# The output stores of a recurrent-and-experts block divided between two DMA queues

## The chip, the cores and the metric

The kernel runs on one NeuronCore of a Trainium2 chip. A core has five engines with instruction streams of their own: TensorE (PE, matmuls; PEld is its weight load), VectorE (DVE), ScalarE (ACT), GpSimd (POOL) and SyncE (SP), which computes nothing and issues transfers. They meet through semaphores. Data is moved between DRAM and the on-chip memory (128 partitions) by 16 DMA engines; here SP, ACT and POOL issue transfers, and each of them has a DMA queue of its own (q1 is SP's and q10 ACT's in the profile). The metric is the device time of one execution in microseconds (us), lower is better.

## The reference, cut to what matters

```python
x = x + _L0_cond_ref(x, cond, Wx, Wh, b)       # tanh recurrence over T = 32 steps
x = x + _L1_cond_ref(x, cond, Wx, Wh, b)       # a second tanh recurrence
x = x + _L2_cond_ref(x, cond, ...)             # 4 gated experts and a shared one, gelu between two matmuls
x = x + _L3_cond_ref(x, cond, weight)          # modulated matmul, demodulated:
#   ys = y * scale
#   d  = rsqrt(einsum('bi,io->bo', ys * ys, weight * weight) + EPS)
#   out = einsum('bsi,io->bso', Efou * ys[:, None, :], weight) * d[:, None, :]
return x                                       # (32 batch, 32 steps, 128) float32: 0.52 MB
```

## The kernel before, in words

All 1024 tokens (32 batch rows times 32 time steps) are worked on at once. Inside the core the tokens are ordered by time step, then batch row, so a tile of 128 tokens holds 4 time steps of all 32 batch rows, and there are 8 tiles. The two recurrences run first, on TensorE and ScalarE, with the first expert units filled in beside them. Then the units of the experts follow (12 units, `UNITS`, 4 blocks of hidden columns each): TensorE computes a block's hidden values, ScalarE applies gelu, VectorE splits the result into a high and a low part, TensorE multiplies down. Their weighted sum with the residual stands in `mix`, features by tokens.

The last layer is done in three groups of tiles, `GROUPS` (line 42): tiles 0 to 3, 4 and 5, and 6 and 7. For each, TensorE multiplies the tokens by the last weight and transposes the residual back to tokens by features, and VectorE multiplies by the demodulation (`o_mm`, line 598) and adds the residual (`o_sb`, line 603). The addition is one instruction for a whole group in groups 0 and 1 and one for each tile in the last; each adds 1 to the semaphore `last_add`, which thus reaches 1 when tiles 0 to 3 stand in `o_sb`, 2 when 4 and 5 do, 3 with tile 6 and 4 with tile 7.

The stores carry `o_sb` to DRAM. One store moves one tile: 128 partitions of 128 floats, that is 128 rows of 512 bytes, 64 KB. On the DRAM side its access pattern has three steps, set by line 225:

```python
out_tiles = out.rearrange("b (k t) d -> t b k d", t=TPT)
```

With TPT = 4 the view of a tile, `out_tiles[:, :, k, :]`, is 4 time steps by 32 batch rows by 128 floats: its outermost dimension is 4. On the chip's side the same tile is 128 partitions. Before, SP issues seven of the eight stores (lines 244 to 247), each group's as soon as `last_add` allows it, and ACT issues the eighth, tile 7 (lines 366 to 368), after all its other work. SP then waits on `stored`, which every store raises by 16 when it has landed (line 248), and with that the program ends.

The order on each engine is the order of the program; no scheduler changes it. The weights are loaded at the start by the same SP queue, in transfers whose outermost dimension is 128 on both sides (lines 241 to 243).

Of the kernel before, what the change touches and what calls it, by code (L numbers as in the profile page):

```python
# [7 lines left out]
P = 128  # L8
NB = H // P
HEAD, WRIST = T // 3, 2 * (T // 3)  # L10
TILES = N // P
TPT = P // B
# [29 lines left out]
GROUPS = [(0, 4, 8, 12), (4, 6, 9, 7), (6, 8, 10, 1)]  # L42
# [26 lines left out]
def build(nc, x, cond, wx0, wh0, b0, wx1, wh1, b1, gate_w, gate_b, time_w, time_b,  # L69
# [4 lines left out]
    with ctx:  # L74
        def sb(name, shape, dt=f32):
            return ctx.enter_context(nc.sbuf_tensor(name, shape, dt))

        def sem(name):
            return ctx.enter_context(nc.semaphore(name))
# [29 lines left out]
        LAST_TILE = GROUPS[-1][0]  # L109
# [3 lines left out]
        o_sb = sb("o_sb", [P, TILES, D])  # L113
# [31 lines left out]
        def rnn_view(layer, t):  # L145

            group = t // G
            bank = hid_ps[3] if layer == 0 and group in (1, 3) else hid_ps[2] if layer == 1 and group == 1 else rnn_ps[layer]
            return bank[:, 0:G * B].rearrange("p (s b) -> p s b", s=G)
# [28 lines left out]
        last_ps, last_mul, last_add, stored = sem("last_ps"), sem("last_mul"), sem("last_add"), sem("stored")  # L178


        def block(n):
            e, t0, t1 = UNITS[n // NB]
            return e, n % NB, t0 * B, (t1 - t0) * B
# [11 lines left out]
        def plain(k):  # L195
            return k < PLAIN or k >= LAST * NB

        def gelu_out(k, n):
            return hid[:, k % HB, 0:n] if k < PSUM_FROM or plain(k) else hid_ps[k % HPS][:, 0:n]

        def xT_chunks(t):
            return sum(1 for k0, _, _, _ in X_CHUNKS if k0 * TPT < t)

        def slot(s):
            k, half = (s - FILL0) // 2, (s - FILL0) % 2
            return (k if s >= FILL0 and half == 0 and k < BLOCKS else None,
                    k - AHEAD if half == 1 and 0 <= k - AHEAD < BLOCKS else None)

        def unit_end(s):
            down = slot(s)[1]  # L210
            return down // NB if down is not None and down % NB == NB - 1 else None
# [13 lines left out]
        out_tiles = out.rearrange("b (k t) d -> t b k d", t=TPT)  # L225


        @blk.sync
        def _(sp):
            sp.dma_start(x_tok[:, 0, :], x_tiles[:, :, 0, :]).then_inc(x_first_in, 16)  # L230
            sp.dma_start(wh0_sb[:], wh0).then_inc(wh0_in, 16)
            sp.dma_start(x_tok[:, 1, :], x_tiles[:, :, 1, :]).then_inc(x_next_in, 16)
            for i in range(TPT):
                sp.dma_start(x_tok[i * B:(i + 1) * B, 2:TILES, :], x_tiles[i, :, 2:TILES, :]).then_inc(x_rest_in, 16)
            sp.dma_start(wx1_sb[:], wx1).then_inc(wx1_in, 16)
            sp.dma_start(wh1_sb[:], wh1).then_inc(wh1_in, 16)
            sp.dma_start(bias_list[0:E * NB, :], eb1.rearrange("e (j d) -> (e j) d", j=NB)).then_inc(list_in, 16)
            sp.dma_start(bias_list[E * NB:(E + 1) * NB, :], sb1.rearrange("(j d) -> j d", j=NB)).then_inc(list_in, 16)
            sp.dma_start(bias_list[(E + 1) * NB:(E + 1) * NB + E, :], eb2).then_inc(list_in, 16)
            sp.dma_start(bias_list[NROWS - 1:NROWS, :], sb2.rearrange("(a d) -> a d", a=1)).then_inc(list_in, 16)  # L240
            for e in WEIGHT_ORDER:
                sp.dma_start(up_raw[:, e, :], up_src[e]).then_inc(up_in[e], 16)
                sp.dma_start(dn_raw[:, e, :, :], dn_src[e].rearrange("(j p) d -> p j d", p=P)).then_inc(dn_in[e], 16)
            for g, (k0, k1, _, _) in enumerate(GROUPS):
                sp.wait_ge(last_add, g + 1)
                for k in range(k0, k1 if g < len(GROUPS) - 1 else k0 + 1):
                    sp.dma_start(out_tiles[:, :, k, :], o_sb[:, k, :]).then_inc(stored, 16)
            sp.wait_ge(stored, 16 * TILES)


        @blk.gpsimd
        def _(pool):
# [23 lines left out]
            def add_unit(u, weighted):  # L276
                _, t0, t1 = UNITS[u]
                cols = slice(t0 * B, t1 * B)

                pool.wait_ge(mix_init, sum(1 for v in shared_units if UNITS[v][1] < t1))  # L280
                nc.gpsimd.tensor_tensor(mix[:, cols], mix[:, cols], weighted, ALU.add).then_inc(mix_step, 1)
                done[0] += 1
                pool.wait_ge(mix_step, done[0])
# [27 lines left out]
        @blk.scalar  # L311
        def _(act):
            act.dma_start(cond_tok[0:B, :], cond).then_inc(cond_in, 16)
            for layer, vec in enumerate((b0, b1)):
                act.dma_start(cond_tok[B + layer:B + layer + 1, :], vec.rearrange("(a d) -> a d", a=1)).then_inc(cond_in, 16)
            nc.scalar.preload_act_table_set("gelu_apprx_tanh_and_others")

            def recurrent(s):
                if s < T:
                    act.wait_ge(pre1_ready, s + 1)  # L320
                    nc.scalar.activation(h1[:, s + 1, :], rnn_view(0, s)[:, s % G, :], ACT.Tanh, bias=rnn_bias[0]).then_inc(tanh1_done, 1)  # L321
                t = s - LAG
                if t >= 0:
                    act.wait_ge(pre2_ready, t + 1)
                    nc.scalar.activation(h2[:, t + 1, :], rnn_view(1, t)[:, t % G, :], ACT.Tanh, bias=rnn_bias[1]).then_inc(tanh2_done, 1)  # L325

            def gelu(k):
                e, j, _, n = block(k)
                act.wait_ge(hid_mm, k + 1)
                if HB <= k < PSUM_FROM:  # L330
                    if k - HB < PLAIN:
                        act.wait_ge(down_done, k - HB + 1)
                    else:
                        act.wait_ge(hid_ready, k - HB - PLAIN + 1)
                nc.scalar.activation(gelu_out(k, n), hid_ps[k % HPS][:, 0:n], ACT.Gelu_apprx_tanh,  # L335
                                     bias=bias_col[:, e * NB + j:e * NB + j + 1]).then_inc(hid_act, 1)
                if k >= PSUM_FROM and not plain(k):
                    act.wait_ge(hid_act, k + 1)
                    act.wait_ge(down_done, k - HB + 1)
                    nc.scalar.activation(hid_hi[:, k % HB, 0:n], gelu_out(k, n), ACT.Identity).then_inc(hid_top_act, 1)  # L340

            def early_unit(u):
                e, t0, t1 = UNITS[u]
                n = (t1 - t0) * B
                act.wait_ge(down_done, (u + 1) * NB)
                nc.scalar.activation(y_sb[:, early_units.index(u), 0:n], y_ps[u % 2][:, 0:n], ACT.Identity,
                                     bias=bias_col[:, (E + 1) * NB + e:(E + 1) * NB + e + 1]).then_inc(y_out, 1)

            act.wait_ge(condT_ready, 1)
            for s in range(ALL_STEPS):  # L350
                if s < STEPS:
                    recurrent(s)
                if s == 0:
                    nc.scalar.activation(sig[:, 0, :], condT, ACT.Tanh, scale=0.5).then_inc(sig_tanh, 1)
                if s == FILL0:
                    act.wait_ge(bias_col_ready, 1)
                if LATE_GELU <= s - 1 < STEPS - 1 and slot(s - 1)[0] is not None:
                    gelu(slot(s - 1)[0])
                if slot(s)[0] is not None and not LATE_GELU <= s < STEPS - 1:
                    gelu(slot(s)[0])  # L360
                if unit_end(s) in early_units:
                    early_unit(unit_end(s))
                if s == GATE_LOGITS + 3:
                    act.wait_ge(z_ready, 1)
                    nc.scalar.activation(gt[:, 4, :], gt[:, 3, :], ACT.Tanh, scale=0.125).then_inc(z_tanh, 1)
            for i, k in enumerate(range(LAST_TILE + 1, TILES)):
                act.wait_ge(last_add, len(GROUPS) + 1 + i)
                act.dma_start(out_tiles[:, :, k, :], o_sb[:, k, :]).then_inc(stored, 16)

        @blk.vector  # L370
        def _(dve):
# [528 lines left out]
```

## Time and profile before

| | |
|---|---|
| median of three runs | 93.94 us (93.63, 93.94 and 100.49) |
| the profiled execution | 93.24 us |
| its span, first to last instruction | 91.3 us, so 1.9 us lie outside it |
| TensorE clock granted | 0.998 of full speed |
| busy in the span | PE 93%, PEld 77%, DVE 68%, ACT 64%, POOL 20% |
| moved by DMA | 4.14 MB, of which 0.52 MB are the output |

How to read the profile: the page gives for each engine the time in which it was busy, and in 40 slices of the span (2.28 us each) the tenths of the slice in which it was. The share of DMA is a mean over the core's 16 DMA engines and counts the times of all packets; where packets of one engine overlap, it can exceed 1. A packet is one contiguous run of bytes, here mostly 512 bytes, or the 4 bytes of a semaphore's increment. DMA-issuing instructions stand in the rows under the engine's queue (SPq, ACTq): their length is what the issue takes of that engine, not the transfer.

### The profile page before, as it was taken

How to read it: one execution, taken by the hardware profiler on the slowest of the kernel's cores; microseconds unless marked ns; L12 is line 12 of the kernel's file. 1: busy time of each engine (PE TensorE's matmuls, PEld its weight loads, DVE VectorE, ACT ScalarE, POOL GpSimd, SP SyncE). 2: the span in 40 equal slices, each digit the busy share in tenths (PEclk: the TensorE clock that was granted, in tenths of full speed). 3: DMA queues.
4: the chain of work that ended last, by engine and by line, in shares of the span. 5: the costliest groups of instructions: out<-in, count | busy, mean ns of one | idle time of the engine just before them, and what ended most of it. 6: DMA issues, size and time to landing. Idle time of an engine off the chain costs nothing.

```text
span 91.3 us, 1564 instructions
## 1 busy us (share of the span) xinstructions
PE 85.2 (93%) x497; PEld 70.6 (77%) x497; DVE 62.0 (68%) x163; ACT 58.8 (64%) x147; POOL 17.9 (20%) x31
## 2 busy tenths in 40 slices
PE   5999999999999999999999989999999999999900
PEld 1356889979999997898888766788888989999600
DVE  0022739977979799699996887683663848659820
ACT  0513456767677667565748999988988989933000
POOL 5870000000000000000000000099750313870000
PEclk9999999999999999999999999999999999999999
DMA  0584999600000000000000000000000000000221
GB/s 9 156 210 140 234 279 340 180 0 0 0 4 4 0 7 0 0 0 0 0 0 0 0 0 7 0 0 0 0 0 0 4 0 0 0 11 9 81 84 56
DMA packets 6246, 4.14 MB, mean 45 GB/s; under 512 B 515, under 2 KB 5566, under 8 KB 6238
## 3 DMA queue, kind: packets, MB, share of 16 engines
q1 hardware_dynamic: 5862, 3.82, 14.7%
q0 software_dynamic: 192, 0.14, 0.6%
q8 instruction: 4, 0.07, 0.3%
q10 hardware_dynamic: 184, 0.08, 0.3%
q14 instruction: 4, 0.03, 0.1%
HBM read 3.52 MB, written 0.52 MB: 44 GB/s over the span
## 4 chain that ended last, share of the span: by engine, by line
PE 74%; DVE 12%; issue 5%; ACT 3%; DVEq 0%
PE y_ps L668 8%; PE hid_ps L762 6%; PE y_ps L789 6%; PE y_ps L791 5%; PE rnn_ps L739 5%; PE y_ps L790 5%; PE rnn_ps L727 5%; PE hid_ps L763 5%; PE hid_ps L764 5%; PE y_ps L785 5%; PE hid_ps L760 5%; DVE hid_lo L490 4%; PE rnn_ps L716 3%; PE hid_ps L727 2%; DVE hid_hi L486 2%
## 5 line engine op out<-in xcount | busy, mean ns | idle before, releaser
L490 DVE TENSOR_TENSOR hid_lo<-hid_ps,hid_hi 128x512 fp32r<-128x512 f32 (+3 forms) x29 | 17.6, 607 | 9.7 <-ACT hid_hi L340 9.5
L335 ACT ACTIVATE hid_ps<-hid_ps,bias_col 128x512 f32<-128x512 f32 (+3 forms) x29 | 17.2, 594 | 2.5 <-PE hid_ps L764 1.1
L340 ACT ACTIVATE hid_hi<-hid_ps 128x512 fp32r<-128x512 f32 (+3 forms) x29 | 15.5, 533 | 0.9
L789 PE MATMUL y_ps<-hid_hi,dn_hi 128*128 128x512 f32 (+3 forms) x36 | 13.8, 382 | 0.2 <-DVE hid_lo L490 0.2
L762 PE MATMUL hid_ps<-x_hi,up_hi 128*128 128x512 f32 (+3 forms) x36 | 13.5, 375 | 0.0
L763 PE MATMUL hid_ps<-x_lo,up_hi 128*128 128x512 f32 (+3 forms) x36 | 12.9, 359 | 0.0
L764 PE MATMUL hid_ps<-x_hi,up_lo 128*128 128x512 f32 (+3 forms) x36 | 12.9, 359 | 0.0
L791 PE MATMUL y_ps<-hid_lo,dn_hi 128*128 128x512 f32 (+3 forms) x36 | 12.9, 359 | 0.0
L790 PE MATMUL y_ps<-hid_hi,dn_lo 128*128 128x512 f32 (+3 forms) x36 | 12.9, 359 | 0.0
L335 ACT ACTIVATE hid<-hid_ps,bias_col 128x128 f32<-128x128 f32 (+4 forms) x19 | 9.4, 496 | 4.7 <-PE hid_ps L760 2.9
L321 ACT ACTIVATE h<-rnn_ps,cond_col 128x32 f32<-128x32 f32 x24 | 6.8, 285 | 7.8 <-PE rnn_ps L727 7.8
L286 POOL TENSOR_TENSOR w_ys<-w_bc,ysT 128x32 f32<-128x32 f32 x1 | 0.3, 253 | 53.0 <-DVE w_bc L659 53.0
L739 PE MATMUL rnn_ps<-h,wh_sb 128*128 128x32 f32 x56 | 10.3, 265 | 0.0
L668 PE MATMUL y_ps<-warm_src 128*128 128x512 bf16 x23 | 9.2, 476 | 1.1 <-DVE warm_src L372 1.1
L325 ACT ACTIVATE h<-rnn_ps,cond_col 128x32 f32<-128x32 f32 x28 | 8.1, 288 | 2.1 <-PE rnn_ps L739 2.0
L727 PEld LDWEIGHTS rnn_ps<-h,wh_sb 128*128 128x128 f32 x48 | 7.6, 189 | 2.1 <-ACT h L321 1.3
L739 PEld LDWEIGHTS rnn_ps<-h,wh_sb 128*128 128x128 f32 x56 | 8.5, 190 | 0.7 <-ACT h L325 0.3
L727 PE MATMUL rnn_ps<-h,wh_sb 128*128 128x32 f32 x48 | 8.4, 256 | 0.2 <-ACT h L321 0.2
L789 PEld LDWEIGHTS y_ps<-hid_hi,dn_hi 128*128 128x128 f32 x36 | 6.8, 188 | 2.1 <-DVE hid_lo L490 0.6
L762 PEld LDWEIGHTS hid_ps<-x_hi,up_hi 128*128 128x128 f32 x36 | 6.8, 188 | 0.9
L764 PEld LDWEIGHTS hid_ps<-x_hi,up_lo 128*128 128x128 f32 x36 | 6.8, 188 | 0.9
L791 PEld LDWEIGHTS y_ps<-hid_lo,dn_hi 128*128 128x128 f32 x36 | 6.8, 188 | 0.9
(142 smaller groups left out, 146.2 us busy)
## 6 DMA issues: line engine op xcount, KB each, us to landing
up_raw<-in_L_cond_ew SPq DMA_DIRECT2D x4, 256.0 KB, 5.9
dn_raw<-in_L_cond_ew SPq DMA_DIRECT2D x4, 256.0 KB, 5.8
out<-o_sb SPq DMA_DIRECT2D x7, 64.0 KB
x_tok<-in_x SPq DMA_DIRECT2D x4, 96.0 KB, 2.9
up_raw<-in_L_cond_sw SPq DMA_DIRECT2D x1, 256.0 KB, 2.8
dn_raw<-in_L_cond_sw SPq DMA_DIRECT2D x1, 256.0 KB, 3.1
x_tok<-in_x SPq DMA_DIRECT2D x2, 64.0 KB
wh_sb<-in_L_cond_Wh SPq DMA_DIRECT2D x2, 64.0 KB, 3.0
```

The lines of the kernel that those rows point to most:

```text
L335: nc.scalar.activation(gelu_out(k, n), hid_ps[k % HPS][:, 0:n], ACT.Gelu_apprx_tanh, bias=bias_col[:, e * NB + j:e * NB + j + 1]).then_inc ...
L340: nc.scalar.activation(hid_hi[:, k % HB, 0:n], gelu_out(k, n), ACT.Identity).then_inc(hid_top_act, 1)
L490: nc.vector.tensor_tensor(hid_lo[:, k % HB, 0:n], gelu_out(k, n), hid_hi[:, k % HB, 0:n].bitcast(f32), ALU.subtract).then_inc(hid_ready, 1)
L668: nc.tensor.matmul(into[:].rearrange("p (r c) -> p r c", c=P), warm_src[:], warm_src[:].rearrange("p (r c) -> p r c", r=1).broadcast_to([P ...
L727: nc.tensor.matmul(rnn_view(0, t)[:, t % G, :], wh0_sb[:], h1[:, t, :], start=False, stop=True, skip_group_check=True).then_inc(pre1_ready, 1)
L739: nc.tensor.matmul(rnn_view(1, t)[:, t % G, :], wh1_sb[:], h2[:, t, :], start=False, stop=True, skip_group_check=True).then_inc(pre2_ready, 1)
L762: nc.tensor.matmul(o, up_hi[:, e, w], x2_hi[:, c0:c0 + n], start=True, stop=False)
L763: nc.tensor.matmul(o, up_hi[:, e, w], x2_lo[:, c0:c0 + n], start=False, stop=False)
L764: nc.tensor.matmul(o, up_lo[:, e, w], x2_hi[:, c0:c0 + n], start=False, stop=True).then_inc(hid_mm, 1)
L789: nc.tensor.matmul(o, dn_hi[:, e, j, :], h_hi, start=j == 0, stop=False)
L790: nc.tensor.matmul(o, dn_lo[:, e, j, :], h_hi, start=False, stop=False)
L791: last = nc.tensor.matmul(o, dn_hi[:, e, j, :], h_lo, start=False, stop=j == NB - 1)
```

## The change

In groups 0 and 1 SP issues the first half of the group's tiles (0 and 1, then 4) and ACT the second half (2 and 3, then 5). Tiles 6 and 7 are each stored by two transfers: SP moves partitions 0 to 63, which are time steps 0 and 1 of the tile, and ACT partitions 64 to 127, time steps 2 and 3. The final wait counts ten stores in place of eight: `stored` must reach 16 x (6 + 2 x 2). No instruction of PE, DVE or POOL is touched, nor any of ACT ahead of its first store.

```diff
             for g, (k0, k1, _, _) in enumerate(GROUPS):
                 sp.wait_ge(last_add, g + 1)
-                for k in range(k0, k1 if g < len(GROUPS) - 1 else k0 + 1):
-                    sp.dma_start(out_tiles[:, :, k, :], o_sb[:, k, :]).then_inc(stored, 16)
-            sp.wait_ge(stored, 16 * TILES)
+                if g < len(GROUPS) - 1:
+                    for k in range(k0, (k0 + k1) // 2):
+                        sp.dma_start(out_tiles[:, :, k, :], o_sb[:, k, :]).then_inc(stored, 16)
+                else:
+                    for i, k in enumerate(range(k0, k1)):
+                        sp.wait_ge(last_add, g + 1 + i)
+                        sp.dma_start(out_tiles[0:TPT // 2, :, k, :], o_sb[0:P // 2, k, :]).then_inc(stored, 16)
+            sp.wait_ge(stored, 16 * (LAST_TILE + 2 * (TILES - LAST_TILE)))
...
-            for i, k in enumerate(range(LAST_TILE + 1, TILES)):
-                act.wait_ge(last_add, len(GROUPS) + 1 + i)
-                act.dma_start(out_tiles[:, :, k, :], o_sb[:, k, :]).then_inc(stored, 16)
+            for g, (k0, k1, _, _) in enumerate(GROUPS[:-1]):
+                act.wait_ge(last_add, g + 1)
+                for k in range((k0 + k1) // 2, k1):
+                    act.dma_start(out_tiles[:, :, k, :], o_sb[:, k, :]).then_inc(stored, 16)
+            for i, k in enumerate(range(LAST_TILE, TILES)):
+                act.wait_ge(last_add, len(GROUPS) + i)
+                act.dma_start(out_tiles[TPT // 2:TPT, :, k, :], o_sb[P // 2:P, k, :]).then_inc(stored, 16)
```

On SP the end of the program, after the last weight load (`dn_raw`), changes as follows; the numbers after the names are the sizes of the access pattern on the DRAM side, outermost first.

```order
 L242 DMA up_raw<-in_L_cond_ew 128x512
 L243 DMA dn_raw<-in_L_cond_ew 128x4x128
-L247 DMA out<-o_sb 4x32x128 [waits last_add]
-L247 DMA out<-o_sb 4x32x128 x3
-L247 DMA out<-o_sb 4x32x128 [waits last_add]
-L247 DMA out<-o_sb 4x32x128
-L247 DMA out<-o_sb 4x32x128 [waits last_add]
+L248 DMA out<-o_sb 4x32x128 [waits last_add]
+L248 DMA out<-o_sb 4x32x128
+L248 DMA out<-o_sb 4x32x128 [waits last_add]
+L252 DMA out<-o_sb 2x32x128 [waits last_add] x2
 L74 UNCONDITIONAL_BRANCH [waits stored]
```

Seven stores became five, and the last two have an outermost dimension of 2 where it was 4.

On ACT, after its last gelu (`hid`, line 335), the program before ends so:

```order
L335 ACTIVATE hid<-hid_ps,bias_col 128x192 [waits hid_mm] x4
L368 DMA out<-o_sb 4x32x128 [waits last_add]
L74 UNCONDITIONAL_BRANCH
```

and the changed one so, where the gelu's line is 340:

```order
L340 ACTIVATE hid<-hid_ps,bias_col 128x192 [waits hid_mm] x4
L374 DMA out<-o_sb 4x32x128 [waits last_add]
L374 DMA out<-o_sb 4x32x128
L374 DMA out<-o_sb 4x32x128 [waits last_add]
L377 DMA out<-o_sb 2x32x128 [waits last_add] x2
L74 UNCONDITIONAL_BRANCH
```

One store became five, all behind ACT's last gelu, and again the last two are halves.

## Rows read from the trace of the kernel before

**Rows 1.** The page, busy tenths in 40 slices, and GB/s moved.

```profile
PE   5999999999999999999999989999999999999900
...
DMA  0584999600000000000000000000000000000221
GB/s 9 156 210 140 234 279 340 180 0 0 0 4 4 0 7 0 0 0 0 0 0 0 0 0 7 0 0 0 0 0 0 4 0 0 0 11 9 81 84 56
```

**Rows 2.** SP's waits from 82 us on: us in total, times, longest.

```profile
SPq L247 <- DVE o_sb L603: 70.7, 2, 69.7
SPq L74 <- DMA out<-o_sb: 3.1, 1, 3.1
```

**Rows 3.** Timeline of the end: start, length, engine, line, operation, [idle before].

```profile
82.18 0.69 DVE L603 TENSOR_TENSOR o_sb<-rnn_ps,o_mm 128x512 f32<-128x512 f32 x1
...
83.17 0.42 ACT L335 ACTIVATE hid<-hid_ps,bias_col 128x192 f32<-128x192 f32 x1 [0.26 <-PE hid_ps L760]
...
84.72 0.42 DVE L603 TENSOR_TENSOR o_sb<-rnn_ps,o_mm 128x256 f32<-128x256 f32 x1
...
86.97 0.49 DVE L603 TENSOR_TENSOR o_sb<-hid_ps,o_mm 128x128 f32<-128x128 f32 x2
87.29 0.54 SPq L247 DMA_DIRECT2D out<-o_sb  x1
87.49 0.66 ACTq L368 DMA_DIRECT2D out<-o_sb  x1
```

**Rows 4.** Instructions on `out`: duration ns min/median/max, first and last start.

```profile
L247 SPq DMA_DIRECT2D out<-o_sb x7: 537/537/601, 82.9 to 87.3; - x7
```

**Rows 5.** Windows: length, busy PE, PEld, DVE, ACT, POOL, PEclk, DMA share, GB/s.

```profile
83.90:84.20 0.30, 0.30 (x5) 0.30 (x3) 0.28 (x1) 0.00 (x0) 0.00 (x0) 1.00 0.03 9
84.20:84.40 0.20, 0.20 (x3) 0.20 (x2) 0.20 (x2) 0.00 (x0) 0.00 (x0) 1.00 0.19 44
84.40:85.00 0.60, 0.60 (x6) 0.60 (x5) 0.57 (x2) 0.00 (x0) 0.00 (x0) 1.00 0.29 85
85.00:89.00 4.00, 1.69 (x11) 1.07 (x9) 2.16 (x7) 0.00 (x0) 0.00 (x0) 1.00 0.28 82
89.00:89.40 0.40, 0.00 (x0) 0.00 (x0) 0.00 (x0) 0.00 (x0) 0.00 (x0) 1.00 0.29 86
...
90.20:90.50 0.30, 0.00 (x0) 0.00 (x0) 0.00 (x0) 0.00 (x0) 0.00 (x0) 1.00 0.29 87
90.50:90.70 0.20, 0.00 (x0) 0.00 (x0) 0.00 (x0) 0.00 (x0) 0.00 (x0) 1.00 0.06 15
```

**Rows 6.** Windows again, while weights are loaded.

```profile
14.00:15.00 1.00, 1.00 (x10) 0.94 (x9) 1.00 (x3) 0.58 (x3) 0.00 (x0) 1.00 1.13 348
```

**Rows 7.** DMA view of all stores, 84 to 90.7 us: packets, then queues.

```profile
DMA packets 1056, 0.52 MB, mean 78 GB/s; under 512 B 32, under 2 KB 1056, under 8 KB 1056
...
q1 hardware_dynamic: 924, 0.46, 23.6%
q10 hardware_dynamic: 132, 0.07, 3.3%
```

**Rows 8.** DMA view, 89.5 to 90.1 us: both queues, share of 16 engines last.

```profile
DMA packets 104, 0.05 MB, mean 86 GB/s; under 512 B 3, under 2 KB 104, under 8 KB 104
...
q10 hardware_dynamic: 55, 0.03, 15.5%
q1 hardware_dynamic: 49, 0.02, 13.2%
```

**Rows 9.** DMA view, 89.5 to 90.6 us, the end of both queues.

```profile
q10 hardware_dynamic: 129, 0.06, 19.5%
q1 hardware_dynamic: 52, 0.02, 7.6%
```

**Rows 10.** DMA view, 85 to 89 us: the queues with packets.

```profile
q1 hardware_dynamic: 663, 0.33, 28.4%
```

**Rows 11.** The chain that ended last, its final pieces: start, length, what.

```profile
86.97 0.29 DVE o_sb L603
```

## The prediction, made before the changed kernel was run

> **What bounds the kernel now.** I began with the page's slices. TensorE is busy up to slice 38 and empty in the last two, while the row of transfers, empty since the weights came in, wakes up in the last four [rows 1]. So the program ends in a stretch of about 4 us in which nothing computes. SP's waits name what it waits for there: after its last issue SP stands 3.1 us until stores have landed [rows 2]. The chain of work ends with the addition that makes the tiles of the last group [rows 11]; what follows it is stores alone. Tile 7 stands at 86.97 + 0.49 = 87.46 us [rows 3], and the span ends at 91.3, so 3.8 us lie behind the last arithmetic.
>
> Are those 3.8 us the latency of the last store, or a backlog? The windows decide it. From 84.4 us to 90.5 the stores move 82 to 87 GB/s at a DMA share of 0.28 to 0.29, without a slice in which it falls off, and both drop together between 90.5 and 90.7 [rows 5]. A tile of 65,536 bytes at 85 GB/s takes 0.77 us. SP issues one in 0.54 us [rows 4], and ACT one in 0.66 [rows 3]. Issue is thus quicker than movement, stores pile up, and the end is set by eight tiles moved one after another: 8 x 0.77 = 6.2 us by the rate, or about 6.4 us from first data (84.1 or 84.2) to last (90.6), that is 0.80 a tile with everything counted. **The bound of the tail is the movement of the stores, not their issue.**
>
> Why 85 GB/s and no more? While weights are loaded, the same SP queue moves 348 GB/s at a share of 1.13 [rows 6]; that is what 16 working engines look like here. The stores have 0.285 / 1.13 = 0.25 of that share and 85 / 348 = 0.24 of the rate. A quarter of 16 engines is four, and four is the outermost size of a store's pattern, where the loads' is 128. A second count agrees: the eight stores make 1056 packets, 32 of them under 512 bytes [rows 7]. Their data is 8 x 128 = 1024 packets, so each store has four small ones besides, and ACT's single store shows 132 = 128 + 4 [rows 7]. Four increments a store means that four engines report its end. So a store with 4 outermost rows runs on four engines, each at about 85 / 4 = 21 GB/s, and the loads' engines run at 348 / 16 = 22: an engine is at its own limit in both.
>
> **The change, part by part.**
>
> Issue divided (tiles 0, 1, 4 on SP; 2, 3, 5 on ACT). SP issues three whole tiles in place of six. ACT is free for it: its last gelu ends at 83.17 + 0.42 = 83.59 us [rows 3], 0.7 us after tiles 0 to 3 are ready, and nothing stands behind the stores on ACT. ACT's issues of tiles 2 and 3 run from 83.6 to about 84.9, and tile 5's from 85.2, after the second group's addition (84.72 + 0.42) [rows 3]. All this is earlier than the engines need it: tiles 0 and 1 keep them busy from 84.15 to 85.7. Does a second queue add rate? When ACT's tile 7 and SP's tile 6 were in motion together (55 and 49 packets) the rate was 86 GB/s [rows 8], and SP's queue alone had 82 [rows 5, 10]. The two share the same four engines. So this part is worth 0, and its cover is the backlog itself; if the backlog were gone, it would be worth the issues saved on SP.
>
> Halves of tiles 6 and 7. Four transfers of 32,768 bytes replace two of 65,536. Their outermost size is 2. The trace has no store of that shape, so I bound it. Below: a half on all 16 engines, as the loads run, 32,768 / 348 GB/s = 0.09 us. Above: a half on one engine, 32,768 / 21.4 = 1.53 us. The nearest row is the store itself, where 4 outermost rows gave 4 engines; I take 2 engines for 2 rows, 42.7 GB/s, 0.77 us for a half. The bytes are the same, but half as many engines carry them.
>
> What four halves take depends on whether SP's and ACT's use the same pair of engines. On the same pair, four halves in turn are 4 x 0.77 = 3.07 us where two tiles took 2 x 0.77 = 1.53: **+1.53 us**. With the overhead in 0.80 a tile it is +1.60. On two different pairs, two by two, they take 1.53: 0. I take the same pair, because two queues were seen on one set of engines: both queues together had 28.7% of the 16 [rows 8], SP's alone 28.4% [rows 10].
>
> A rule of the Trainium skill bears on that choice. "DMA: Bandwidth & Descriptors", in the section "Why a DMA increments its semaphore by 16 and not by 1", has a transfer run on the largest number of engines up to 16 that divides the slowest dimension of both sides, and on the hardware queues on the lowest-numbered ones of the core. By it both halves have the same two engines, and the sum is the one I take; no row here shows which engines they are.
>
> Is there always work for the pair? It has six whole tiles first, until 84.15 + 6 x 0.77 = 88.8 us. SP's half of tile 6 is issued at 87.29 and, with 1.2 us from issue to data (82.9 [rows 4] to 84.1 [rows 5]), is there by 88.5. ACT's store took longer, from 87.49 [rows 3] to just before 89.5, since only 3 of its 132 packets lay ahead of that [rows 7, 9]; 2.0 us after an issue at 87.3 is 89.3, and SP's half keeps the pair busy until 89.6. The halves of tile 7 follow 0.6 us later. So no gap opens.
>
> Everything else: matmuls, gelus and additions are the same instructions in the same order, cost 0. SP's extra wait on `last_add` lies between two issues and holds up only tile 7's half, which the pair reaches late in any case: 0, covered by the same backlog.
>
> **The sum.** The profiled execution took 93.24 us with a span of 91.3. 93.24 + 1.53 = 94.77. That execution stands 0.70 under the median of the three runs shown, 93.94, and 0.39 under the lowest; the third, 100.49, is an outlier, and the two that agree have a mean of 93.8. I add 0.55 to come to their level: **95.3 us**, +1.6%.
>
> **The rivals.**
>
> *Not slower: the halves run on two different pairs.* SP's half is partitions 0 to 63 and ACT's 64 to 127; if engines go by partition, or by queue, four engines carry the last two tiles as before. For it: only that each half comes from another side of the memory. Against: rows 8, where one set of engines serves both queues. It decides as soon as the share at the end stays at 0.28. Time: 93.8. Chance 0.12.
>
> *Faster: a queue, not an engine, has the limit of 85 GB/s.* Then two queues move twice as much, no backlog forms, and the end follows the last issue: ACT's halves are issued from 87.29, 2 x 0.66 long, to 88.6; 0.65 us later (84.15 less 83.50, the end of SP's first issue of 0.60 [rows 4]) data starts, and 0.38 for a half gives 89.65 in place of 90.6. That is -0.95, 92.8 us. Against: rows 8, and the loads' 348 GB/s on one queue. Chance 0.03.
>
> *Faster: the halves spread over all 16 engines.* Mechanism here: the last two tiles leave the four loaded engines and take 0.09 us a half, so the last one ends at about 89.4, -1.2 us: 92.6. Against: whole stores of the same kind of view had four increments each. The Trainium skill's page named above, in "Rules for kernel authors", states that transfers of two partition halves both spray over all 16 engines and that splitting them gains nothing. Chance 0.03.
>
> *Slower than forecast.* Two queues in turn on the same two engines for 3 us, and ten stores' overheads on them in place of eight; what the trace gives for that is 0.03 a store (0.80 less 0.77), and no loss where both queues moved. I allow 0.5: 95.8. Chance 0.06.
>
> **How the numbers follow.** The forecast has the remaining 0.76. Its own range is 94.5 to 95.9: the base from 93.24 to 93.94, the addition from 1.4 to 1.65, with a few tenths for the state of a run. With the slower rival above and the upper part of the not-slower one below, 94.1 to 96.2 holds 8 in 10. A half on one engine (+4.6 us) is left out, as 4 rows gave 4 engines. A change of 2% is about what a measurement of this kernel can tell from none, and 2% of 93.94 is 1.88 us; the forecast, 1.4 over the median, lies 0.5 below that bound, so a fifth of its chance and most of the slower rival's go beyond: 0.23 slower. Even the faster rivals stay mostly within 2%: 0.03 faster, 0.74 within.
>
> **What would show it.** Right: in the profile of the changed kernel the share stays near 0.28 and the rate near 85 GB/s until about 88.8 us, and then both halve, to about 0.14 and 43 GB/s, until about 92.1; each half shows 64 packets and two small ones; SP's wait for the stores, with its last issue ending at about 88.4, is 4.1 us. Wrong: if 85 GB/s lasts to the end (the first rival), if the rate rises over 100 GB/s between 84 and 88 (the second), or if it rises near the end (the third). If the last data comes at 92.1 and the time does not grow, the sum's frame, span plus 1.9 us, is what failed.

## The result, and the profile after

The changed kernel takes 95.33 us in the median of six runs, against 93.78 for the kernel before in six, the three known ahead of the prediction among them. Run against run the ratio is **1.0158, with a 95% interval from 1.0104 to 1.0212**: slower by 1.5 us. That is clear of no change at all; on which side of 2% it lies is not clear, as the interval reaches just beyond. The ratios here and below, unlike these two medians, leave out the slow executions of either kernel, nearly all of them 7 to 14 us longer with TensorE's clock granted at 0.84 to 0.90 of full speed, and of the profiles shown only that of the run without ACT's halves is of such an execution. The rows below are from a profile with a span of 93.4 us, of an execution that took 95.29 us.

The page of the changed kernel, the same slices as in [rows 1]; a slice is now 2.34 us:

```profile
PE   5999999999999999999999899999999999999300
...
DMA  0586899200000000000000000000000000002210
GB/s 10 160 199 143 250 342 328 81 0 0 0 7 0 0 7 0 0 0 0 0 0 0 0 7 0 0 0 0 0 0 4 0 0 0 11 0 58 86 55 25
```

TensorE's row ends where it did, at about 87 us. The row of transfers ends in 2, 2, 1, 0 with 58, 86, 55 and 25 GB/s, where the kernel before ended in 2, 2, 1 with 81, 84 and 56: a slice with a low rate has been added at the end. The windows of the end, columns as in [rows 5], show the step:

```profile
84.60:85.20 0.60, 0.60 (x5) 0.60 (x4) 0.57 (x3) 0.00 (x0) 0.00 (x0) 1.00 0.28 76
85.20:86.00 0.80, 0.64 (x7) 0.45 (x5) 0.71 (x3) 0.00 (x0) 0.00 (x0) 1.00 0.26 63
86.00:89.20 3.20, 1.14 (x6) 0.71 (x6) 1.53 (x5) 0.00 (x0) 0.00 (x0) 1.00 0.29 86
89.20:89.50 0.30, 0.00 (x0) 0.00 (x0) 0.00 (x0) 0.00 (x0) 0.00 (x0) 1.00 0.24 70
89.50:92.20 2.70, 0.00 (x0) 0.00 (x0) 0.00 (x0) 0.00 (x0) 0.00 (x0) 0.89 0.14 41
92.20:92.50 0.30, 0.00 (x0) 0.00 (x0) 0.00 (x0) 0.00 (x0) 0.00 (x0) 0.50 0.12 36
92.50:92.70 0.20, 0.00 (x0) 0.00 (x0) 0.00 (x0) 0.00 (x0) 0.00 (x0) 0.50 0.05 15
```

Apart from a dip to 63 GB/s around 85.6 us, share 0.29 and 86 GB/s hold until the six whole tiles are through, at about 89.4 us; then both halve, to 0.14 and 41 GB/s, for the 3.2 us in which the four halves are moved. In [rows 5] the first pair of numbers lasted to the end. The additions and issues of the end, timeline, columns as in [rows 3]:

```profile
87.25 0.49 DVE L612 TENSOR_TENSOR o_sb<-hid_ps,o_mm 128x128 f32<-128x128 f32 x2
87.58 1.11 ACTq L377 DMA_DIRECT2D out<-o_sb  x2
87.64 1.38 SPq L252 DMA_DIRECT2D out<-o_sb  x2
```

The last addition ends at 87.74 us. From there to the end of the span (93.4) it is 5.7 us, where the kernel before had 3.8 (91.3 less 87.46); this stretch is called the tail below. SP's waits after the stores are issued, answering to [rows 2]:

```profile
SPq L74 <- DMA out<-o_sb: 4.0, 1, 4.0
```

And the DMA view of the pair's stretch, 89.5 to 92.7 us, answering to [rows 8]:

```profile
DMA packets 252, 0.12 MB, mean 39 GB/s; under 512 B 8, under 2 KB 252, under 8 KB 252
...
q1 hardware_dynamic: 132, 0.07, 6.8%
q10 hardware_dynamic: 120, 0.06, 6.7%
```

Both queues have about the same share here, 6.8 and 6.7% of 16 engines, and together half of the 0.28 that a whole store on four engines showed. There are 8 small packets, two for each of the four halves.

### The profile page after: what moved, and what is told of

The parts are those of the page before. It is cut to its first block, busy times and chain, and to the rows that moved or that the text cites. A ratio compares the mean times of both kernels' runs of the same rounds, so it can differ in the third digit from the quotient of the medians.

```text
span 104.8 us, 1567 instructions
## 1 busy us (share of the span) xinstructions
PE 96.6 (92%) x497; PEld 82.5 (79%) x497; DVE 62.6 (60%) x163; ACT 60.0 (57%) x147; POOL 17.9 (17%) x31
## 4 chain that ended last, share of the span: by engine, by line
PE 73%; DVE 11%; issue 4%; ACT 2%; DMA 2%; ACTq 1%; DVEq 0%
PE y_ps L794 7%; PE rnn_ps L748 7%; PE hid_ps L769 6%; PE hid_ps L771 6%; PE rnn_ps L736 6%; PE hid_ps L772 5%; PE y_ps L798 5%; PE hid_ps L773 5%; PE y_ps L800 5%; PE y_ps L799 5%; DVE hid_lo L499 4%; PE y_ps L677 3%; PE rnn_ps L725 3%; DMA cond_tok<-in_L_cond_b 2%; PE rnn_ps L713 2%
## 5 line engine op out<-in xcount | busy, mean ns | idle before, releaser
L771 PE MATMUL hid_ps<-x_hi,up_hi 128*128 128x512 f32 (+3 forms) x36 | 14.5, 402 | 0.0
L772 PE MATMUL hid_ps<-x_lo,up_hi 128*128 128x512 f32 (+3 forms) x36 | 13.7, 380 | 0.0
L773 PE MATMUL hid_ps<-x_hi,up_lo 128*128 128x512 f32 (+3 forms) x36 | 13.5, 375 | 0.0
L748 PE MATMUL rnn_ps<-h,wh_sb 128*128 128x32 f32 x56 | 13.4, 328 | 0.0
L736 PEld LDWEIGHTS rnn_ps<-h,wh_sb 128*128 128x128 f32 x48 | 11.3, 267 | 2.4 <-ACT h L326 1.3
L748 PEld LDWEIGHTS rnn_ps<-h,wh_sb 128*128 128x128 f32 x56 | 12.7, 272 | 0.4
L736 PE MATMUL rnn_ps<-h,wh_sb 128*128 128x32 f32 x48 | 10.2, 301 | 0.2 <-ACT h L326 0.2
L677 PE MATMUL y_ps<-warm_src 128*128 128x512 bf16 x23 | 8.6, 449 | 1.1 <-DVE warm_src L381 1.1
L794 PE MATMUL y_ps<-hid,dn_raw 128*128 128x128 f32 (+2 forms) x24 | 9.5, 507 | 0.0
L769 PE MATMUL hid_ps<-x2T,up_raw 128*128 128x128 f32 (+2 forms) x24 | 8.6, 448 | 0.0
L771 PEld LDWEIGHTS hid_ps<-x_hi,up_hi 128*128 128x128 f32 x36 | 7.3, 204 | 1.0
```

The source lines that it names most:

```text
L736: nc.tensor.matmul(rnn_view(0, t)[:, t % G, :], wh0_sb[:], h1[:, t, :], start=False, stop=True, skip_group_check=True).then_inc(pre1_ready, 1)
L748: nc.tensor.matmul(rnn_view(1, t)[:, t % G, :], wh1_sb[:], h2[:, t, :], start=False, stop=True, skip_group_check=True).then_inc(pre2_ready, 1)
L771: nc.tensor.matmul(o, up_hi[:, e, w], x2_hi[:, c0:c0 + n], start=True, stop=False)
L772: nc.tensor.matmul(o, up_hi[:, e, w], x2_lo[:, c0:c0 + n], start=False, stop=False)
L773: nc.tensor.matmul(o, up_lo[:, e, w], x2_hi[:, c0:c0 + n], start=False, stop=True).then_inc(hid_mm, 1)
L794: nc.tensor.matmul(o, dn_raw[:, e, j, :], hid[:, k % HB, 0:n], start=j == 0, stop=j == NB - 1).then_inc(down_done, 1)
```

## The experiments

The theory to be tested: a store runs on as many engines as its outermost size on the DRAM side, four for a whole tile and two for a half, and the halves of both queues share the same two. The rivals: the divided issue or a second queue is what costs (or gains), the number of transfers costs, the halves have a pair each, or stores to DRAM are slow in any shape.

**The changed kernel once more.** No edit; it gave the rows above.

> The changed kernel once more, for a second profile. Theory (a store runs on as many engines as its outermost size, and both halves on the same two): 1.6% slower than the kernel before; the DMA share stays near 0.28 until about 1.6 us after the last addition (six whole tiles of 0.77 us each from first data) and then stands near 0.14 at 43 GB/s for about 3 us; last data about 4.7 us after the last addition, where the kernel before had 3.1. Rival (the slowdown lies in an earlier stretch, in TensorE's clock or in ACT): the stretch up to the last addition is longer than the 87.5 us of the kernel before, at the same granted clock, and the tail is as long as before.

Measured: 1.0156 times the kernel before (1.0115 to 1.0197). The stretch to the last addition was 87.74 us in the profile, against 87.46; the tail grew by 1.8 us. The slowdown lies in the tail, as the theory has it; the rival's longer stretch accounts for 0.3 at most. Five of the profiles below, at the same granted clock up to there and with nothing changed ahead of the last addition, have it end between 87.24 and 87.80 us, so 0.3 is no more than the difference of single executions.

**Only the issue divided.** From the kernel before:

```diff
-                for k in range(k0, k1 if g < len(GROUPS) - 1 else k0 + 1):
+                for k in range(k0, (k0 + k1) // 2):
                     sp.dma_start(out_tiles[:, :, k, :], o_sb[:, k, :]).then_inc(stored, 16)
...
+            for g, (k0, k1, _, _) in enumerate(GROUPS[:-1]):
+                act.wait_ge(last_add, g + 1)
+                for k in range((k0 + k1) // 2, k1):
+                    act.dma_start(out_tiles[:, :, k, :], o_sb[:, k, :]).then_inc(stored, 16)
             for i, k in enumerate(range(LAST_TILE + 1, TILES)):
```

> Only the first part of the change: tiles 0, 1, 4 and 6 are stored whole by SP, 2, 3, 5 and 7 whole by ACT. Theory (four engines at their limit, shared by both queues): same time as the kernel before, within 0.3 us; the rate stays at 85 GB/s with both queues moving, about 6.3 us from first data to last. Rival (the limit is that of a queue): the rate between first data and last rises to as much as 170 GB/s, and the time falls by up to 0.9 us. Rival (ACT's queue is slower to start, 2.0 us from issue to data, and its stores end last): up to 0.5 us slower.

Measured: 0.9987 times the kernel before (0.9960 to 1.0013), the narrowest interval of all. Windows and, for 84 to 90.7 us, the queues:

```profile
84.60:90.40 5.80, 1.93 (x13) 1.31 (x11) 2.40 (x7) 0.00 (x0) 0.00 (x0) 0.99 0.28 82
```

```profile
q1 hardware_dynamic: 527, 0.26, 13.6%
q10 hardware_dynamic: 528, 0.26, 13.5%
```

Each queue now has half of the packets and half of the share, and the sum is what SP's queue had alone: 0.28 and 82 GB/s [rows 5]. Two queues move no more than one. That settles both rivals of this run. The Trainium skill has it as a rule, in "DMA: Bandwidth & Descriptors", section "Issuing engines are not separate DMA queues", that several issuing engines save issue time alone; the trace agrees.

**Only the halves.** From the changed kernel, tiles 0 to 5 back on SP:

```diff
-                    for k in range(k0, (k0 + k1) // 2):
+                    for k in range(k0, k1):
...
-            for g, (k0, k1, _, _) in enumerate(GROUPS[:-1]):
-                act.wait_ge(last_add, g + 1)
-                for k in range((k0 + k1) // 2, k1):
-                    act.dma_start(out_tiles[:, :, k, :], o_sb[:, k, :]).then_inc(stored, 16)
```

> Only the second part: tiles 0 to 5 are stored whole by SP as before, tiles 6 and 7 in halves by SP and ACT. Theory: all of the slowdown is here, 1.5 to 1.6 us over the kernel before, same time as the changed kernel; share 0.14 for the last 3 us. Rival (the slowdown comes from ACT's issuing of tiles 2, 3 and 5, or from two queues that interleave over all of the stores): the time is that of the kernel before, within 0.3 us.

Measured: 1.0156 times the kernel before (1.0101 to 1.0211), the ratio of the whole change. Its windows, before and after the step:

```profile
84.40:89.00 4.60, 2.07 (x13) 1.45 (x12) 2.50 (x8) 0.00 (x0) 0.00 (x0) 1.00 0.28 81
89.10:92.00 2.90, 0.00 (x0) 0.00 (x0) 0.00 (x0) 0.00 (x0) 0.00 (x0) 0.75 0.14 39
```

The two parts of the change are thus separate, 0 and all of it.

**All tiles in halves.** From the kernel before: the loops over the stores are replaced on both queues, and the final wait counts sixteen. The new one of SP:

```diff
...
+            for k in range(TILES):
+                sp.wait_ge(last_add, 1 if k < 4 else 2 if k < 6 else k - 3)
+                sp.dma_start(out_tiles[0:TPT // 2, :, k, :], o_sb[0:P // 2, k, :]).then_inc(stored, 16)
+            sp.wait_ge(stored, 16 * 2 * TILES)
...
```

and ACT the same loop with the other half.

> The suspected cost made four times as large: all eight tiles are stored in halves, 2x32x128, partitions 0 to 63 by SP and 64 to 127 by ACT. Theory (two engines for each half, the same two): 16 halves of 0.77 us in turn, 12.3 us from first data instead of 6.4, last data near 96.5 us, about 6 us slower than the kernel before, share 0.14 and 43 GB/s throughout. Rival (each queue's halves have a pair of their own): share 0.28, the time of the kernel before. Rival (the cost lies in the number of transfers, not in the engines): 16 transfers in place of 10 at 0.03 us each, 0.3 us over the kernel before.

Measured: 1.0688 times the kernel before (1.0634 to 1.0742), 6.4 us more; the theory had said about 6, the rivals 0 and 0.3. Windows, and the DMA view from 83 us to 98:

```profile
85.00:97.00 12.00, 1.70 (x11) 1.08 (x9) 2.17 (x7) 0.00 (x0) 0.00 (x0) 0.75 0.14 40
97.00:97.50 0.50, 0.00 (x0) 0.00 (x0) 0.00 (x0) 0.00 (x0) 0.00 (x0) 0.50 0.09 27
```

```profile
DMA packets 1056, 0.52 MB, mean 35 GB/s; under 512 B 32, under 2 KB 1056, under 8 KB 1056
```

The bytes and the number of packets are those of the kernel before [rows 7]; the share is half all the way, with both queues at work, and 16 halves take 13 us, 0.82 us each in place of 0.77. Sixteen transfers make 32 small packets, two each, where eight made 32, four each: two engines report the end of a half.

**One queue's halves left out.** From the changed kernel; SP's final wait then counts eight stores, and half of tiles 6 and 7 is not stored:

```diff
-            for i, k in enumerate(range(LAST_TILE, TILES)):
-                act.wait_ge(last_add, len(GROUPS) + i)
-                act.dma_start(out_tiles[TPT // 2:TPT, :, k, :], o_sb[P // 2:P, k, :]).then_inc(stored, 16)
```

> The changed kernel without ACT's halves of tiles 6 and 7: their partitions 64 to 127 are not stored at all. Theory (both queues' halves stand in turn on one pair of engines): the pair has two halves fewer to move, 1.5 us; the time falls to that of the kernel before, within 0.3 us, and is 1.6% under the changed kernel. Rival (two pairs): the halves of ACT ran beside SP's, and the time stays that of the changed kernel.

Measured: 0.9998 times the kernel before (0.9933 to 1.0064); the interval is wide, as it rests on two executions, but 1.0158 is outside it. If ACT's halves had had engines of their own, leaving them out would have given nothing. In its profile (span 102.9 us, last addition at 98.98) the tail stands some 11 us later, at a granted clock of 1.00. Windows of the whole tiles and of SP's two halves:

```profile
95.70:100.70 5.00, 2.51 (x16) 1.89 (x14) 2.94 (x9) 0.00 (x0) 0.00 (x0) 1.00 0.28 79
100.80:102.00 1.20, 0.00 (x0) 0.00 (x0) 0.00 (x0) 0.00 (x0) 0.00 (x0) 1.00 0.14 44
```

The halves of one queue alone have the 0.14 and 44 GB/s that the halves of both queues had together, 0.14 and 41: the two queues share one pair. In the DMA view, from 95 us on, six whole stores of 132 packets and two halves of 66 make 924:

```profile
DMA packets 924, 0.46 MB, mean 58 GB/s; under 512 B 28, under 2 KB 924, under 8 KB 924
```

and 28 small ones are 6 x 4 + 2 x 2.

**The stores cut by time step.** From the kernel before; one store now carries one time step of a whole group, and the last group's wait until both its tiles stand. SP, with ACT the same for time steps 2 and 3:

```diff
...
             for g, (k0, k1, _, _) in enumerate(GROUPS):
-                sp.wait_ge(last_add, g + 1)
-                for k in range(k0, k1 if g < len(GROUPS) - 1 else k0 + 1):
-                    sp.dma_start(out_tiles[:, :, k, :], o_sb[:, k, :]).then_inc(stored, 16)
-            sp.wait_ge(stored, 16 * TILES)
+                sp.wait_ge(last_add, g + 1 if g < len(GROUPS) - 1 else g + TILES - LAST_TILE)
+                for t in range(TPT // 2):
+                    sp.dma_start(out_tiles[t, :, k0:k1, :], o_sb[t * B:(t + 1) * B, k0:k1, :]).then_inc(stored, 16)
+            sp.wait_ge(stored, 16 * TPT * len(GROUPS))
...
```

> Stores cut the other way: one for each of the four time steps of a tile and for a whole group at once, 32 batch rows outermost (sizes 32x4x128 for the first group, 32x2x128 for the others), SP the steps 0 and 1, ACT 2 and 3; the last group's four when both its tiles stand. Theory (engines as the outermost size allows, up to 16): the rate passes 200 GB/s, no backlog is left when the last addition ends, and the end follows the last issue: 87.5 plus two issues of 0.45 to 0.66 us, 0.65 us to first data, 0.1 to move and 0.4 to be noticed, the span shorter by 1.0 to 1.5 us than before, the time near 92.5. Rival (85 GB/s is the limit of stores to DRAM whatever their shape): the rate stays at 85 GB/s and the time at that of the kernel before. Rival (stores of many short transfers cost more at their start): 0.5 us faster at most.

Measured: **0.9861 times the kernel before (0.9812 to 0.9910)**, 1.3 us faster, from three executions of 91.76, 92.27 and 92.42 us. That excludes the rival of 0.5 us at most. Windows of the three groups' stores, the DMA view from 84 us to 89.7 with its 40 slices, and the end of the timeline:

```profile
84.20:85.30 1.10, 1.10 (x10) 1.10 (x9) 1.03 (x4) 0.00 (x0) 0.00 (x0) 1.00 0.90 226
86.30:87.20 0.90, 0.89 (x6) 0.47 (x5) 0.78 (x3) 0.00 (x0) 0.00 (x0) 1.00 0.57 145
88.60:89.60 1.00, 0.00 (x0) 0.00 (x0) 0.00 (x0) 0.00 (x0) 0.00 (x0) 1.00 0.52 131
89.60:90.40 0.80, 0.00 (x0) 0.00 (x0) 0.00 (x0) 0.00 (x0) 0.00 (x0) 1.00 0.00 0
```

```profile
DMA  1689999960000000386168100000000016815830
DMA packets 1216, 0.53 MB, mean 92 GB/s; under 512 B 192, under 2 KB 1216, under 8 KB 1216
```

```profile
87.31 0.49 DVE L604 TENSOR_TENSOR o_sb<-hid_ps,o_mm 128x128 f32<-128x128 f32 x2
87.83 0.79 SPq L247 DMA_DIRECT2D out<-o_sb  x2
87.83 0.85 ACTq L369 DMA_DIRECT2D out<-o_sb  x2
```

The same bytes in rows of the same 512 bytes move at up to 226 GB/s with a share of 0.90, and 192 small packets for 12 stores are 16 each: with 32 rows outermost a store runs on 16 engines. So 85 GB/s was no limit of stores to DRAM. Nor does the number of partitions decide: a store here has 32 of them, fewer than a half's 64. Between the groups nothing is left to move (the zeros), and from the last addition (87.80) to the end of the span (90.4) it is 2.6 us in place of 3.8. The span is 0.9 us shorter than in the profile before, just under the 1.0 to 1.5 expected. The same page of the Trainium skill, in "Rules for kernel authors", asks for an outermost dimension that is a multiple of 16 to use all engines; 0.90 against 0.28 agrees with that.

**The same, issued by SP alone.** `range(TPT // 2)` becomes `range(TPT)` on SP, and ACT's loop is gone.

> The stores by time step, 32 rows outermost, but all twelve issued by SP. Theory (with the movement spread over 16 engines the issue is the bound of the tail): after the last addition SP issues four where two stood on each queue, 2 x 0.45 to 2 x 0.55 us more; the time lies 0.8 to 1.1 us over the version that divides them, still 0.2 to 0.5 us under the kernel before. Rival (dividing the issue is worth nothing here either): the time of the version that divides them.

Measured: 0.9896 times the kernel before (0.9850 to 0.9942). SP's issues: all twelve, duration min/median/max and first and last start in us; and SP's wait for the stores.

```profile
L247 SPq DMA_DIRECT2D out<-o_sb x12: 316/427/457, 83.1 to 89.0; - x12
```

```profile
SPq L74 <- DMA out<-o_sb: 1.1, 1, 1.1
```

The last issue ends at 89.0 + 0.43 = 89.4 us, 1.75 after this run's last addition (87.64); divided, the last one ends at 88.68, 0.88 after it (87.80). So the issues end 0.9 us later, about the two issues of 0.45 to 0.55 us expected; from the last addition to the end of the span it is 3.3 us against 2.6, 0.7 more. The time did not come out as expected: the two versions lie 0.3 us apart where 0.8 to 1.1 had been put, with overlapping intervals, and this one is 1.0 us under the kernel before (0.5 to 1.4) where 0.2 to 0.5 had been put. That the divided issue is worth something once no backlog is left is thus seen in the tails of one profile of each version, and in the time it isn't settled.

## Why the prediction was right, step by step

- **The bound: movement, not issue.** Right. Dividing the issue alone changed nothing (0.9987), and a store on more engines shortened the tail by 1.2 us at the same number of bytes.
- **Four engines for a whole store, two for a half.** Right. Four were read from a quarter of the share and from four small packets a store; the halves show two, and half the share. Stores by time step, 32 outermost, show 16. So the rows bear out the step at three sizes: 2 and 4 outermost gave 2 and 4 engines, 32 gave 16.
- **Both halves on the same pair: +1.53 us.** Right by the time: 93.78 x 0.0158 is 1.48. Leaving out ACT's halves took the whole of it away, and SP's halves alone had the share of both. Which two engines they are is not in these rows; only that two are at work, and both queues on them. The rival of two pairs is out.
- **The rival that the halves spread over all 16 engines** had the Trainium skill's sentence in "Rules for kernel authors" with it, that the halves of a tile both spray over 16. Here they ran on two, share 0.14; the measurement decides. What the rule says of the gain, that there is none in splitting, holds.
- **The faster rival, a limit in the queue,** is out by the 82 GB/s of two queues.
- **ACT's 2.0 us from issue to data** was carried over to the halves as if it were the lag of its queue. In the stores by time step, with no backlog, ACT's first data came 0.9 us after the start of its first issue (83.52 to 84.42), and SP's 0.85. So more than half of the 2.0 us was the wait behind SP's tiles. Nothing in the sum hung on it, as the pair had work either way.
- **Sizes within the tail.** The six whole tiles were expected to be through 4.65 us after first data (84.15 to 88.8); in the profile they took about 5.0 (84.4 to 89.4), with a dip to 63 GB/s at the start that the sum did not have. The halves took 3.2 us in place of 3.07. SP's wait for the stores was put at 4.1 us and is 4.0, but its start at 88.4 and is 89.0: SP's two issues began 0.35 us later, in this run whose last addition was 0.3 later, and took 1.38 us in place of 1.1. Why they took longer is not shown; with the halves alone it was ACT's two that were long (1.49 us), and SP's took 1.10. That shift cost nothing, as the pair had work throughout. So the span of this profile came out at 93.4, 0.6 over the 92.8 that the sum implies: 0.3 of it lies ahead of the last addition, and some 0.3 in the tail, which grew by 1.8 us. With the halves alone the tail is 5.8 us, 1.9 more than before. The profiles are thus nearer to the prediction's other figure, +1.60 with the overhead of a store, and the time (+1.48, interval 1.0 to 2.0) can't tell the two apart. That the forecast of 95.3 fell within 0.03 us of the median is luck, with executions between 94.61 and 95.34.
- **The chances.** A fifth of 0.76 and all of the 0.06 make 0.21, not the 0.23 given for slower than 2%. Nothing else rests on that sum.

## What to carry to other kernels

Before dividing a transfer over queues, read its DMA share: a share well under that of the loads, flat until it drops, meant here that four engines carried everything, and another queue only added its packets to theirs. Look then at the outermost size of the access pattern on both sides, and cut the transfer so that each piece keeps a large one there, as the 32 of the stores by time step; halving the outermost 4 halved the engines. Dividing the issue brought nothing while there was a backlog (0.9987); what it brings without one, the times here leave open.

## What the runs showed of the hardware that had not been expected

Issues can take much longer than in [rows 4]. In the kernel with all tiles in halves:

```profile
L246 SPq DMA_DIRECT2D out<-o_sb x8: 557/700/1347, 82.9 to 88.7; - x8
L367 ACTq DMA_DIRECT2D out<-o_sb x8: 569/783/1610, 83.2 to 89.5; - x8
```

The issue of a half took up to 1.35 us on SP and 1.61 on ACT, and the last two of each engine were the longest (SP's 1.35 and 1.33, after 0.56 to 0.73 for its first six). Where ACT issued no halves, SP's two took 0.53 and 0.52. That points at the backlog, but the cause is not shown: the two engines also issued side by side there, and in the kernel before SP's whole stores piled up as well and none of their issues took over 0.60 us [rows 4]. So a long issue can be a sign of engines that are behind, and no proof of it.

Beside that, the granted clock at the end of a long tail falls from 1.00 to 0.50, that is from 2.4 to 1.2 GHz, with TensorE idle since 87.2 us (the windows of the changed kernel, 0.50 from 92.2 us on). The mean clock of the kernels with the longer tails is lower by this (0.990 in this profile, 0.998 in the one before), and nothing waits for TensorE there.
